# Layer 3's slice attention on one Trainium2 core: two projections, a softmax and the weighted sums, run as one phase over 25 blocks

## The chip, the cores and the metric

The kernel is one program on one core of a Trainium2 chip. The metric is device time in microseconds (us) from a whole execution; lower is better. The program computes four layers of a network on a graph of 3125 nodes with 256 features each, and the change touches only the last part of the last layer. All numbers are float32.

## The reference, cut to what matters

The part that is changed is the slice attention of layer 3, on the normalised node features `x` (3125 x 256):

```
fx_mid = x @ W_fx + b_fx                       # 3125 x 512, as 8 heads of 64
x_mid  = x @ W_x  + b_x                        # 3125 x 512, as 8 heads of 64
temp = clip(temperature, 0.1, 5.0)             # one per head
slice_weights = softmax((x_mid @ W_slice + b_slice) / temp)   # per node and head, over 64 slices
slice_norm  = slice_weights summed over the nodes
slice_token = (slice_weights^T @ fx_mid) / (slice_norm + 1e-05)   # per head 64 x 64
... small attention among the 64 slices of a head, giving out_slice ...
out = (slice_weights @ out_slice) @ W_out + b_out
```

## The kernel before, in words

The 3125 nodes lie as T = 25 blocks of P = 125 rows. X holds them in SBUF, 256 columns to a block. Layer 3's attention is `ffn3`, the last thing but the store of the result. It is a row of phases. A phase (`Phase`) is a piece of program for all engines that ends with a barrier of all engines, so nothing of one phase lies beside anything of the next. The order is:

- `row_stats`: mean and scale of each row.
- `load_many`: SP (SyncE) issues the loads of W_fx (WF), b_fx (bF, one row) and b_out, and waits for them.
- `ffn3_weights`: five more loads, then W_x, W_slice and the temperature are multiplied into one 256 x 512 matrix WS and one row bS, so that a block's logits are one product.
- `project` with WS: writes the logits of all blocks to SW (125 x 12800).
- `project` with WF: writes the features of all blocks to FX, 129 columns to each pair of heads, with the last one left free.
- `softmax3`: over the whole of SW at once, five VectorE instructions (DVE in the profile) and one exponential on ScalarE (ACT).
- `ffn3_tokens`: the free columns of FX are set to 1, then four products to a block, one for each pair of heads, add the weighted sums of features over all 25 blocks in four PSUM banks (the column of ones gives slice_norm). DVE divides by it, and writes tok.
- `ffn3_attention`, and a last `project` that multiplies SW by the result and adds to X.

In `project` the engines work one behind the other on a block. ACT normalises it (xt, L596), TensorE (PE) transposes it in two halves (pT, L620), DVE copies the transpose to SBUF (xT, L668), PE multiplies it by the weights in two halves (pO, L629) and DVE adds the bias on the way out of PSUM (L686). The buffers are five deep, and PE transposes two blocks ahead of the product. The bias row is spread over 125 partitions once, by a product with ones (L610) and a copy (L653). Each engine takes its instructions in the order of the code; semaphores alone tie the engines to each other.

A float32 product of 512 columns stands in the trace as two MATMUL records, a transpose as one. So a block's product of two halves shows as x4, its two transposes as x2, and its four products in the tokens phase as x8.

Of the kernel before, what the change touches and what calls it, by code (L numbers as in the profile page):

```python
# [8 lines left out]
ALU = mybir.AluOpType  # L9
ACT = mybir.ActivationFunctionType  # L10
AX = mybir.AxisListType.X
# [4 lines left out]
D = 256  # L16
T = 25
P = N // T
KD = D // 128
# [23 lines left out]
class Phase:  # L43
# [36 lines left out]
    def sb(self, name, shape, dt=F32):  # L80
        return self.stack.enter_context(self.nc.sbuf_tensor(f"{self.name}_{name}", shape, dt))
# [46 lines left out]
def over(ap, shape):  # L128

    return ap.unsqueeze(2).to_broadcast(shape)  # L130
# [2910 lines left out]
H3 = 8  # L3041
G3 = 64
IN3 = H3 * G3
HP = H3 // 2
FXW = HP * 129
# [46 lines left out]
                                   over(tr[0:1, :], [1, H3, G3]), ALU.mult))  # L3092


def softmax3(nc, L, pairs):

    rows, runs = pairs
    with Phase(nc, "soft3") as ph:
        s_ch, s_v, s_e = ph.sem("ch"), ph.sem("v"), ph.sem("e")
        m = ph.sb("m", [rows, runs])  # L3100
        l3 = L[:].rearrange("p (r g) -> p r g", g=G3)
        sh = [rows, runs, G3]
        with nc.Block() as block:

            @block.vector
            def _(v):
                ch = Chain(v, s_ch)
                ch(v.tensor_reduce(m[:], l3, AX, ALU.max))
                ch(v.tensor_tensor(l3, l3, over(m[:], sh), ALU.subtract))
                v.sem_inc(s_v, 1)  # L3110
                v.wait_ge(s_e, 1)
                ch(v.tensor_reduce(m[:], l3, AX, ALU.add))
                ch(v.reciprocal(m[:], m[:]))
                ch(v.tensor_tensor(l3, l3, over(m[:], sh), ALU.mult))

            @block.scalar
            def _(act):
                act.wait_ge(s_v, 1)
                act.activation(L[:], L[:], ACT.Exp).then_inc(s_e, 1)


def ffn3_tokens(nc, C, SW, FX, tok):

    with Phase(nc, "tok3") as ph:
        s_one, s_ch, s_all = ph.sem("one"), ph.sem("ch"), ph.sem("all")
        rn = ph.sb("rn", [128, HP])
        pS = ph.ps("pS", HP)
        with nc.Block() as block:

            @block.tensor  # L3130
            def _(pe):
                pe.wait_ge(s_one, 1)

                for t in range(T):
                    for p in range(HP):
                        a, b = t * IN3 + p * 128, t * FXW + p * 129
                        last = pe.matmul(pS[p][:, 0:129], SW[:, a:a + 128], FX[:, b:b + 129], start=(t == 0),
                                         stop=(t == T - 1))
                last.then_inc(s_all, 1)

            @block.vector
            def _(v):
                ch = Chain(v, s_ch)
                v.memset(FX[:].rearrange("p (n c) -> p n c", c=129)[:, :, 128:129], 1.0).then_inc(s_one, 1)
                v.wait_ge(s_all, 1)
                for p in range(HP):
                    ch(v.tensor_scalar(rn[:, p:p + 1], pS[p][:, 128:129], 1e-5, None, ALU.add))
                ch(v.reciprocal(rn[:], rn[:]))
                for p in range(HP):
                    for b in (0, 64):  # L3150
                        ch(v.tensor_scalar(tok[b:b + 64, p * G3:(p + 1) * G3], pS[p][b:b + 64, b:b + 64],
                                           rn[b:b + 64, p:p + 1], None, ALU.mult))


def ffn3_attention(nc, C, tok, wq, wk, wv, wo, V):
# [118 lines left out]
def ffn3(nc, C, X, rstd, nbias, dr):  # L3274
    with ExitStack() as st:
        sb = lambda n, s: st.enter_context(nc.sbuf_tensor(f"f3_{n}", s, F32))
        SW, V, bo = sb("SW", [P, T * IN3]), sb("V", [128, HP * D]), sb("bo", [1, D])
        row_stats(nc, X, rstd, nbias, 1e-5)
        with ExitStack() as s2:
            sc = lambda n, s: s2.enter_context(nc.sbuf_tensor(f"f3_{n}", s, F32))  # L3280
            FX, WS, bS = sc("FX", [P, T * FXW]), sc("WS", [128, KD * IN3]), sc("bS", [1, IN3])
            WF, bF, tok = sc("WF", [128, KD * IN3]), sc("bF", [1, IN3]), sc("tok", [128, HP * G3])
# [119 lines left out]
```

## Time and profile before

| | |
|---|---|
| Median of 3 runs | 7406.46 us (7404.74 to 7411.48) |
| The profiled execution's own time | 7418.86 us |
| Its span in the profile | 7417.1 us |
| Busy PE, DVE, ACT, POOL over the whole span | 58%, 52%, 33%, 46% |
| Mean granted TensorE clock | 0.766 of 2.4 GHz |

The shares of busy time are means over some sixty phases with different limits, so they say little of this change. What counts is the last 380 us of the span. They are read with the view by stretches and in order of time. In a row of the timeline the first number is the start in us from the span's start and the second the time until the last of the named instructions ends; in square brackets stands how long the engine had been idle, and what released it. A matmul's end is modelled, so the start of the next instruction on PE tells more than the end of the last.

### The profile page before, as it was taken

Reading aid. Unit: us, or ns where it says so; the run is one execution under the profiler, and the core shown is the slowest. Engines: PE = TensorE matmul, PEld = TensorE weight load, DVE = VectorE, ACT = ScalarE, POOL = GpSimd, SP = SyncE. Lnnn points to the kernel's source line nnn. Section 1 sums busy time; section 2 is a strip of 40 time slices with the busy share of each in tenths; the row PEclk is TensorE's granted clock in tenths of the full one; section 3 lists DMA queues with packets and bytes.
Section 4 is the critical chain, followed back from the end, with each engine's and each line's share of the span. In section 5 each row is a group of like instructions: output and inputs, shape, how many; then the busy total and the mean of one; then the engine's idle time right before and its main releaser. Section 6 shows DMA issues by size and latency. Waiting matters only on the chain. (4 is left out here: it accounts for less than half of the span.)

```text
span 7417.1 us, 77235 instructions
## 1 busy us (share of the span) xinstructions
PE 4288.0 (58%) x16520; PEld 2981.9 (40%) x16521; DVE 3885.5 (52%) x9082; ACT 2449.0 (33%) x7319; POOL 3396.3 (46%) x3234
## 2 busy tenths in 40 slices
PE   1002766293688588866994000377599956666366
PEld 1001443252444344444663000366477734454234
DVE  7123777204666666543112788766621147776752
ACT  1002555111344244422331455333333324444121
POOL 4777776102477377600113677577500008886000
PEclk8555666596899799957996555688789968888677
DMA  3104222221466455521002200255400015555000
GB/s 108 36 20 45 51 51 38 68 84 48 145 209 210 109 158 160 150 74 55 30 30 51 17 2 2 65 151 151 100 18 8 9 49 192 196 190 168 6 3 21
DMA packets 450797, 608.01 MB, mean 82 GB/s; under 512 B 263755, under 2 KB 338438, under 8 KB 436375
## 3 DMA queue, kind: packets, MB, share of 16 engines
q0 software_dynamic: 146816, 293.58, 15.3%
q1 hardware_dynamic: 303641, 310.81, 13.4%
q8 instruction: 101, 1.65, 0.1%
q14 instruction: 239, 1.96, 0.1%
HBM read 464.58 MB, written 139.39 MB: 81 GB/s over the span
## 5 line engine op out<-in xcount | busy, mean ns | idle before, releaser
L1190 POOL DMA_INDIRECT conv_G<-table,hdr x880 | 833.2, 947 | 511.4 <-POOLq L62 224.1
L2805 POOL DMA_INDIRECT sum_G<-table,hdr x440 | 600.7, 1365 | 909.0 <-POOLq L62 775.2
L1314 PE MATMUL conv_pS<-conv_G,conv_OH 128*125 128x256 f32 x1760 | 553.3, 418 | 261.9 <-issue 154.1
L1264 DVE TENSOR_TENSOR g_acc<-conv_pS,g_acc 125x256 f32 x880 | 371.8, 423 | 415.0 <-PE conv_pS L1314 410.7
L1217 ACT ACTIVATE conv_G<-conv_G,hdr 128x256 f32<-128x256 f32 x880 | 418.2, 503 | 419.0 <-DMA conv_G<-table,hdr 415.8
L2162 POOL DMA_INDIRECT max_G<-tscore,hdr x440 | 439.6, 999 | 229.3 <-issue 135.9
L823 POOL DMA_INDIRECT att_G<-table,hdr x440 | 475.1, 1080 | 144.7 <-issue 138.7
L2348 POOL DMA_INDIRECT sum_G<-table,hdr x440 | 437.5, 994 | 193.6 <-issue 133.1
L499 POOL DMA_INDIRECT sorted_rows<-front_pay,front_sl x416 | 416.4, 1001 | 209.2 <-issue 126.5
L1314 PEld LDWEIGHTS conv_pS<-conv_G,conv_OH 128*125 128x125 f32 x1760 | 293.1, 193 | 519.6 <-issue 303.3
L2834 PE MATMUL sum_pS<-sum_M,sum_OH 128*125 128x256 f32 x880 | 312.2, 440 | 287.3 <-DVE g_acc L2883 265.4
L1017 PE MATMUL att_pS<-att_Wt,att_OH 128*125 128x261 f32 x880 | 385.3, 597 | 156.6 <-DVE att_Wt L898 141.3
L2819 ACT ACTIVATE sum_PQ<-sum_PQ,hdr 128x64 f32<-128x64 f32 x1320 | 321.1, 333 | 443.6 <-DVE sum_PQ L2864 443.6
L2175 ACT ACTIVATE max_msk<-max_pen,g_U 128x125 f32<-128x125 f32 x880 | 302.8, 392 | 332.0 <-DVE max_pen L2206 323.4
L2186 PE MATMUL max_pS<-ident,max_large 128*125 128x128 f32 x100 | 17.6, 325 | 632.6 <-DVE max_large L2220 631.1
L620 PE MATMUL project_pT<-ident,project_xt 125*128 125x125 f32 x750 | 178.2, 336 | 343.5 <-DVE project_xt L662 175.9
L1017 PEld LDWEIGHTS att_pS<-att_Wt,att_OH 128*125 128x125 f32 x880 | 235.4, 289 | 272.7 <-issue 168.0
L2400 PE MATMUL sum_pS<-sum_Wt,sum_OH 128*125 128x260 f32 x880 | 294.9, 482 | 65.1 <-DVE sum_Wt L2441 64.9
L1000 PE MATMUL att_pT<-ident,att_gm 128*4 128x128 f32 x55 | 22.9, 416 | 533.0 <-DVE att_gm L866 533.0
L2365 ACT ACTIVATE sum_Wt<-sum_G,sum_Wt 128x64 f32<-128x64 f32 x880 | 216.0, 333 | 348.3 <-DMA sum_G<-table,hdr 348.3
L2834 PEld LDWEIGHTS sum_pS<-sum_M,sum_OH 128*125 128x125 f32 x880 | 177.6, 215 | 363.0 <-DVE g_acc L2883 269.9
L987 ACT ACTIVATE att_Wt<-att_M,att_Wt 128x64 f32<-128x64 f32 x1320 | 321.1, 334 | 0.1
(535 smaller groups left out, 10297.4 us busy)
## 6 DMA issues: line engine op xcount, KB each, us to landing
paths<-conv_TP SPq DMA_DIRECT2D x55, 1024.0 KB, 4.7
sum_TW<-paths SPq DMA_DIRECT2D x55, 1024.0 KB, 6.1
sum_OH<-onehots SPq DMA_DIRECT2D x110, 500.0 KB, 3.6
onehots<-conv_OH SPq DMA_DIRECT2D x55, 500.0 KB
exp_w<-in_L_ffn_w SPq DMA_DIRECT2D x16, 1024.0 KB
f_W<-in_L_ffn_W SPq DMA_DIRECT2D x16, 1024.0 KB, 9.4
conv_G<-table,hdr POOLq DMA_INDIRECT x880, 2.9
sum_G<-table,hdr POOLq DMA_INDIRECT x880, 3.7
```

The costliest lines, as they stand in the source:

```text
L499: pool.indirect_dma_start(out=sorted_rows, out_offset=bass.IndirectOffsetOnAxis(ap=sls[j][0:lanes, t:t + 1], axis=0), in_=pays[j][0:lanes, ...
L823: pool.indirect_dma_start(out=G[g % 2][:, t * F0:(t + 1) * F0], out_offset=None, in_=table, in_offset=bass.IndirectOffsetOnAxis(ap=hdr[:, ...
L987: done = act.activation(w3[:, t, h * A0:h * A0 + HD], messages(g)[:, t, 0:HD], ACT.Copy, scale=w3[:, t, h * A0 + HD:(h + 1) * A0])
L1017: pe.matmul(pS[k % RP][0:P, 0:S0], OH[g % 2][:, t * P:(t + 1) * P], weighted(g)[:, t, :], start=True, stop=True).then_inc(s_mm, 1)
L1190: pool.indirect_dma_start(out=G[u][:], out_offset=None, in_=table, in_offset=bass.IndirectOffsetOnAxis(ap=hdr[:, k * HB + SRC:k * HB + SRC ...
L1217: act.activation(G[u][:], G[u][:], ACT.Copy, scale=hdr[:, k * HB + WGT:k * HB + WGT + 1]).then_inc(s_wg, 1)
L1264: v.tensor_tensor(a, pS[k % RP][0:P, 0:D], a, ALU.add).then_inc(s_acc, 1)
L1314: pe.matmul(pS[k % RP][0:P, 0:D], OH[g % 2][:, u * P:(u + 1) * P], G[u][:], start=True, stop=True).then_inc(s_mm, 1)
L2162: pool.indirect_dma_start(out=G[g % 2][:, t * NH:(t + 1) * NH], out_offset=None, in_=tscore, in_offset=bass.IndirectOffsetOnAxis(ap=hdr[:, ...
L2348: pool.indirect_dma_start(out=G[g % 3][:, t * D:(t + 1) * D], out_offset=None, in_=table, in_offset=bass.IndirectOffsetOnAxis(ap=hdr[:, k ...
L2805: pool.indirect_dma_start(out=G[g % 3][:, t * GW:t * GW + D], out_offset=None, in_=table, in_offset=bass.IndirectOffsetOnAxis(ap=hdr[:, k ...
L2834: pe.matmul(pS[k % RP][0:P, 0:D], oh, rows(M, g, D)[:, t, :], start=True, stop=False)
```

## The change

`softmax3` and `ffn3_tokens` are gone, and so are the two calls of `project` ahead of them. One new phase, `ffn3_slices`, does all four jobs block by block, written out for the 25 blocks without loops. It leaves the arithmetic on blocks as it was, with one exception: b_fx isn't added to each block's features. It is multiplied by slice_norm / (slice_norm + 1e-05) and added once, to tok. For that it is loaded as bfb, spread over partitions in eight pieces of 64 x 64. The features now leave PSUM on ACT instead of DVE.

```diff
-            project(nc, C, X, rstd, nbias, w=WS, F=IN3, brow=bS[:], out=SW)
-            project(nc, C, X, rstd, nbias, w=WF, F=IN3, brow=bF[:], out=FX, pieces=HP)
-            softmax3(nc, SW, (P, T * H3))
-            ffn3_tokens(nc, C, SW, FX, tok)
+            ffn3_slices(nc, C, X, rstd, nbias, WS, bS[:], WF, bfb, SW, FX, tok)
...
-                           (bF[:], dr["b_fx"].unsqueeze(0)), (bo[:], dr["b_out"].unsqueeze(0))])
+                           (bo[:], dr["b_out"].unsqueeze(0))]
+                      + [(bfb[b * G3:(b + 1) * G3, p * G3:(p + 1) * G3],
+                          dr["b_fx"][(2 * p + b) * G3:(2 * p + b + 1) * G3].unsqueeze(0).to_broadcast([G3, G3]))
+                         for p in range(HP) for b in range(2)])
...
+def ffn3_slices(nc, C, X, rstd, nbias, WS, bS, WF, bfb, SW, FX, tok):
+    RX = 2
+    LATE = 2
...
+        xt = ph.ring("xt", RX, [P, D])
+        xT = ph.ring("xT", RX, [128, KD * P])
...
+        pT, pL, pF, pS = ph.ps("pT"), ph.ps("pL", 2), ph.ps("pF"), ph.ps("pS", HP)
...
+            def _(act):
+                def normal(t):
+                    if t >= RX:
+                        act.wait_ge(s_tr, t + 1 - RX)
+                    act.activation(xt[t % RX][:], X[:, t * D:(t + 1) * D], ACT.Identity, ...).then_inc(s_norm, 1)
+                for t in range(RX):
+                    normal(t)
+                act.wait_ge(s_one, 1)
+                for t in range(T):
+                    act.wait_ge(s_mf, t + 1)
+                    act.activation(FX[...], pF[0][0:P, :]..., ACT.Copy).then_inc(s_fe, 1)
+                    if t + RX < T:
+                        normal(t + RX)
+                    act.wait_ge(s_v, t + 1)
+                    act.activation(SW[block t], SW[block t], ACT.Exp).then_inc(s_e, 1)
...
+            def _(pe):
+                def turn(t):
+                    pe.wait_ge(s_norm, t + 1)
+                    if t:
+                        pe.wait_ge(s_ev, t)
+                    (two transposes into pT, the last .then_inc(s_tr, 1))
+                def logits(t):
+                    pe.wait_ge(s_ev, t + 1)
+                    if t >= 2:
+                        pe.wait_ge(s_lo, t - 1)
+                    (two products with WS into pL[t % 2], the last .then_inc(s_ml, 1))
+                def features(t):
+                    if t:
+                        pe.wait_ge(s_fe, t)
+                    (two products with WF into pF, the last .then_inc(s_mf, 1))
+                def tokens(t):
+                    pe.wait_ge(s_sw, t + 1)
+                    pe.wait_ge(s_fe, t + 1)
+                    (four products of SW and FX into pS[0..3])
...
+                turn(0)
+                for t in range(T):
+                    if t + 1 < T:
+                        turn(t + 1)
+                    logits(t)
+                    features(t)
+                    if t >= LATE:
+                        tokens(t - LATE)
+                for t in range(T - LATE, T):
+                    last = tokens(t)
+                last.then_inc(s_all, 1)
...
+                def turned(t):     # copy pT to xT: waits s_tr, and s_mf of block t - RX; gives s_ev
+                def shifted(t):    # add bias to pL[t % 2] into SW (s_lo), reduce max, subtract it (s_v); waits s_ml
+                def weights(t):    # waits s_e: reduce sum, reciprocal, multiply (s_sw)
+                turned(0)
+                for t in range(T):
+                    if t + 1 < T:
+                        turned(t + 1)
+                    if t:
+                        weights(t - 1)
+                    shifted(t)
+                weights(T - 1)
+                v.wait_ge(s_all, 1)
+                (4 copies of 128 x 1, add, reciprocal, multiply, 4 products of 128 x 64 by a scalar,
+                 8 scalar_tensor_tensor of 64 x 64 into tok)
```

In this diff the lines in round brackets and the three comments on DVE's helpers stand for code of the same content.

The change moves instructions on PE. The first listing is PE's order in the loop body of the first projection before (L620 are transposes, L629 products with WS; the rows between are register work).

```order
-L620 MATMUL project_pT<-ident,project_xt 128x125 x2
-L626 REGISTER_ALU
-L629 MATMUL project_pO<-f_WS,project_xT 125x512 x2
-L618 REGISTER_ALU
-L620 MATMUL project_pT<-ident,project_xt 128x125 x2
-L629 MATMUL project_pO<-f_WS,project_xT 125x512 x2
```

Before, the products of features and of tokens stood in later phases. The second listing is PE's order in the new phase from block 1 on (L3144 transposes, L3155 logits, L3163 features, L3172 tokens).

```order
+L3144 MATMUL slice_65_pT<-ident,slice_65_xt 128x125 x2
+L3155 MATMUL slice_65_pL<-f_WS,slice_65_xT 125x512 x2
+L3163 MATMUL slice_65_pF<-f_WF,slice_65_xT 125x512 x2
+L3144 MATMUL slice_65_pT<-ident,slice_65_xt 128x125 x2
+L3155 MATMUL slice_65_pL<-f_WS,slice_65_xT 125x512 x2
+L3163 MATMUL slice_65_pF<-f_WF,slice_65_xT 125x512 x2
+L3172 MATMUL slice_65_pS<-f_FX,f_SW 128x129 x4
```

Here one transposed block serves both products, and only the tokens of block t - 2 stand between the features of block t and the transposes of block t + 2.

The third listing is ACT's order at the start of the new phase (L3122 normalises a block, L3130 copies the features of a block out of PSUM, L3135 is the exponential).

```order
+L3122 ACTIVATE slice_65_xt<-X,nbias,rstd 125x256 x2
+L3130 ACTIVATE f_FX<-slice_65_pF 125x4x128
+L3122 ACTIVATE slice_65_xt<-X,nbias,rstd 125x256
+L3135 ACT_TABLE_LOAD
+L3135 ACTIVATE f_SW<-f_SW 125x512
+L3130 ACTIVATE f_FX<-slice_65_pF 125x4x128
+L3122 ACTIVATE slice_65_xt<-X,nbias,rstd 125x256
+L3135 ACTIVATE f_SW<-f_SW 125x512
```

The normalisation of block t + 2 now stands behind the copy of block t's features; before, ACT did nothing else in a projection. There is one table load, at the first exponential, as before.

The last listing is SP's, in `load_many`.

```order
 L739 DMA f_WF<-in_L_ffn_W_fx 128x2x512
-L739 DMA f_bF<-in_L_ffn_b_fx 1x512
 L739 DMA f_bo<-in_L_ffn_b_out 1x256
+L739 DMA f_bfb<-in_L_ffn_b_fx 64x64 x8
```

One issue goes and eight come, ahead of the wait that ends the phase.

## Rows read from the trace of the kernel before

**Rows 1.** The busy-time view by stretches: us, busy and count per engine, clock, DMA
```profile
7077.00:7123.00 46.00, 45.36 (x138) 21.02 (x136) 23.82 (x47) 9.96 (x17) 0.00 (x0) 1.00 0.00 0
7177.00:7245.00 68.00, 0.00 (x0) 0.00 (x0) 55.49 (x6) 12.15 (x2) 0.00 (x0) 0.51 0.00 0
7245.00:7271.00 26.00, 24.87 (x200) 24.68 (x200) 0.55 (x4) 0.00 (x0) 0.00 (x0) 0.90 0.01 2
```

**Rows 2.** Order of time in the first projection, all engines: start, us, what
```profile
7078.14 0.38 PE L620 MATMUL project_pT<-ident,project_xt 125*128 125x125 f32 x2
...
7078.35 1.88 PE L629 MATMUL project_pO<-f_WS,project_xT 128*125 128x512 f32 x4
7078.47 0.69 DVE L686 TENSOR_TENSOR f_SW<-project_pO,project_bias 125x512 f32 x1 [0.95 <-PE project_pO L629]
7078.69 0.60 ACT L596 ACTIVATE project_xt<-X,nbias,rstd 125x256 f32 x1 [1.33 <-PE project_pT L620]
...
7079.07 0.41 DVE L668 COPY project_xT<-project_pT 128x250 f32<-128x250 f32 x1
...
7080.07 0.38 PE L620 MATMUL project_pT<-ident,project_xt 125*128 125x125 f32 x2
```

**Rows 3.** Order of time, softmax to the end of the tokens phase
```profile
7215.91 13.48 DVE L3112 TENSOR_REDUCE soft_m<-f_SW 125x200 f32<-125x12800 f32 x1 [10.99 <-ACT f_SW L3119]
...
7271.50 2.52 DVE L3151 TENSOR_SCALAR f_tok<-tok_pS,tok_rn 64x64 f32<-64x64 f32 x8
```

**Rows 4.** Order of time at the start of the first projection
```profile
7067.12 0.68 DVE L3090 TENSOR_TENSOR f_bS<-w_pB,w_tr 1x512 f32<-1x512 f32 x1
...
7069.01 2.57 ACT L596 ACTIVATE project_xt<-X,nbias,rstd 125x256 f32 x5 [28.50 <-PEq L606]
...
7071.11 0.69 DVE L653 COPY project_bias<-project_pO 125x512 f32<-125x512 f32 x1 [3.31 <-PE project_pO L610]
...
7072.02 1.07 DVE L668 COPY project_xT<-project_pT 128x250 f32<-128x250 f32 x3 [0.22 <-DVE project_bias L653]
...
7072.57 3.77 PE L629 MATMUL project_pO<-f_WS,project_xT 128*125 128x512 f32 x4
...
7076.42 1.88 PE L629 MATMUL project_pO<-f_WS,project_xT 128*125 128x512 f32 x4
```

**Rows 5.** Groups by line, ACT, whole span: busy us, mean ns of one
```profile
L1883 ACT ACTIVATE exp_h<-exp_pH 128x512 f32<-128x512 f32 x56 | 34.0, 608 | 41.8 <-PE exp_pH L1930 41.7
```

**Rows 6.** Groups by line, DVE, the last 418 us
```profile
L3248 DVE TENSOR_REDUCE att_m<-att_at 128x4 f32<-128x256 f32 x1 | 0.4, 419 | 0.0
```

**Rows 7.** Order of time on PE in layer 3's neighbour sum, behind a stall
```profile
6369.84 0.70 PE L2834 MATMUL sum_pS<-sum_M,sum_OH 128*125 128x256 f32 x2 [0.33 <-DVE g_acc L2883]
6370.38 0.59 PE L2836 MATMUL sum_pS<-sum_PQ,sum_OH 128*125 128x256 f32 x2
```

**Rows 8.** Order of time in layer 2's gate product, ACT to PE
```profile
5938.73 0.27 ACT L2647 ACTIVATE exp_gT<-exp_pHa 8x125 f32<-8x125 f32 x1 [5.98 <-PE exp_pHa L2606]
...
5939.05 0.69 PE L2608 MATMUL exp_pY<-exp_bo,exp_gT 8*125 8x256 f32 x2 [0.35 <-ACT exp_gT L2647]
```

**Rows 9.** The busy-time view: neighbour sum, and layer 2's gate product
```profile
6375.00:6380.00 5.00, 2.91 (x14) 2.17 (x13) 4.08 (x7) 0.33 (x2) 4.09 (x4) 1.00 0.83 320
5950.00:5985.00 35.00, 28.16 (x56) 10.48 (x56) 8.03 (x19) 4.77 (x18) 0.00 (x0) 0.50 0.00 0
```

**Rows 10.** Order of time of layer 3's loads: SPq is SP's DMA queue
```profile
7042.79 0.23 SPq L739 DMA_DIRECT2D f_bo<-in_L_ffn_b_out  x1
...
7048.16 0.59 SPq L3064 DMA_DIRECT2D w_wl<-in_L_ffn_W_slice  x1
7048.79 0.44 SPq L3065 DMA_DIRECT2D w_bl<-in_L_ffn_b_slice  x1
7049.27 0.36 SPq L3066 DMA_DIRECT2D w_tr<-in_L_ffn_temperature  x1
7052.34 0.17 DVE L3083 TENSOR_SCALAR w_tr<-w_tr 128x8 f32<-128x8 f32 x1 [11.27 <-DMA w_tr<-in_L_ffn_temperature]
```

More of the change, by code:

```diff
@@ L3092, in _, with heads @@
                                    over(tr[0:1, :], [1, H3, G3]), ALU.mult))
[L3095 to L3102, printed above, removed]
-        with nc.Block() as block:
[L3105 to L3114, printed above, removed]
+def ffn3_slices(nc, C, X, rstd, nbias, WS, bS, WF, bfb, SW, FX, tok):
+    RX = 2
+    LATE = 2
+    with Phase(nc, "slice3") as ph:
+        s_norm, s_tr, s_ev, s_b, s_ml, s_mf, s_lo, s_fe, s_v, s_e, s_sw, s_one, s_all, s_ch, s_m, s_d = (
+            ph.sem(n) for n in ("norm", "tr", "ev", "b", "ml", "mf", "lo", "fe", "v", "e", "sw", "one", "all", "ch", "m", "d"))
+        xt = ph.ring("xt", RX, [P, D])
+        xT = ph.ring("xT", RX, [128, KD * P])
+        bias = ph.sb("bias", [P, IN3])
+        m = ph.ring("m", 2, [P, H3])
+        r = ph.ring("r", 2, [P, H3])
+        nm, rn, add = ph.sb("nm", [128, HP]), ph.sb("rn", [128, HP]), ph.sb("add", [128, HP * G3])
+        pT, pL, pF, pS = ph.ps("pT"), ph.ps("pL", 2), ph.ps("pF"), ph.ps("pS", HP)
+        sh = [P, H3, G3]
+        def heads(t):
+            return SW[:, t * IN3:(t + 1) * IN3].rearrange("p (h g) -> p h g", g=G3)
+        with nc.Block() as block:
@@ L3116, in _ @@
             @block.scalar
             def _(act):
[L3118 to L3128, printed above, removed]
+                def normal(t):
+                    if t >= RX:
+                        act.wait_ge(s_tr, t + 1 - RX)
+                    act.activation(xt[t % RX][:], X[:, t * D:(t + 1) * D], ACT.Identity, bias=nbias[:, t:t + 1],
+                                   scale=rstd[:, t:t + 1]).then_inc(s_norm, 1)
@@ L3130, in _ @@
             @block.tensor
             def _(pe):
-                pe.wait_ge(s_one, 1)
-                for t in range(T):
+                def turn(t):
+                    pe.wait_ge(s_norm, t + 1)
+                    if t:
+                        pe.wait_ge(s_ev, t)
+                    for c in range(KD):
+                        last = pe.transpose(pT[0][:, c * P:(c + 1) * P], xt[t % RX][:, c * 128:(c + 1) * 128],
+                                            C["ident"][0:P, 0:P])
+                    last.then_inc(s_tr, 1)
@@ new lines, in logits @@
+                def logits(t):
+                    pe.wait_ge(s_ev, t + 1)
+                    if t == 1:
+                        pe.wait_ge(s_b, 2)
+                    if t >= 2:
+                        pe.wait_ge(s_lo, t - 1)
+                    for c in range(KD):
+                        last = pe.matmul(pL[t % 2][0:P, :], xT[t % RX][:, c * P:(c + 1) * P], WS[:, c * IN3:(c + 1) * IN3],
+                                         start=(c == 0), stop=(c == KD - 1))
+                    last.then_inc(s_ml, 1)
@@ new lines, in features @@
+                def features(t):
+                    if t:
+                        pe.wait_ge(s_fe, t)
+                    for c in range(KD):
+                        last = pe.matmul(pF[0][0:P, :], xT[t % RX][:, c * P:(c + 1) * P], WF[:, c * IN3:(c + 1) * IN3],
+                                         start=(c == 0), stop=(c == KD - 1))
+                    last.then_inc(s_mf, 1)
+                def tokens(t):
+                    pe.wait_ge(s_sw, t + 1)
+                    pe.wait_ge(s_fe, t + 1)
@@ L3138, in _ @@
                                          stop=(t == T - 1))
+                    return last
+                pe.matmul(pL[1][0:P, :], C["ones"][0:1, 0:P], bS, start=True, stop=True).then_inc(s_b, 1)
+                turn(0)
[8 more added lines that the diff above has]
+                    last = tokens(t)
                 last.then_inc(s_all, 1)
@@ new lines, in shifted @@
+                def shifted(t):
+                    v.wait_ge(s_ml, t + 1)
+                    v.tensor_tensor(SW[:, t * IN3:(t + 1) * IN3], pL[t % 2][0:P, :], bias[:], ALU.add).then_inc(s_lo, 1)
+                    v.wait_ge(s_lo, t + 1)
+                    ch(v.tensor_reduce(m[t % 2][:], heads(t), AX, ALU.max))
+                    v.tensor_tensor(heads(t), heads(t), over(m[t % 2][:], sh), ALU.subtract).then_inc(s_v, 1)
+                def weights(t):
+                    v.wait_ge(s_e, t + 1)
+                    ch(v.tensor_reduce(r[t % 2][:], heads(t), AX, ALU.add))
+                    ch(v.reciprocal(r[t % 2][:], r[t % 2][:]))
+                    v.tensor_tensor(heads(t), heads(t), over(r[t % 2][:], sh), ALU.mult).then_inc(s_sw, 1)
@@ L3148, in _ @@
+                ch(last)
+                ch(v.tensor_scalar(rn[:], nm[:], 1e-5, None, ALU.add))
                 ch(v.reciprocal(rn[:], rn[:]))
+                ch(v.tensor_tensor(nm[:], nm[:], rn[:], ALU.mult))
+                for p in range(HP):
+                    last = v.tensor_scalar(add[:, p * G3:(p + 1) * G3], bfb[:, p * G3:(p + 1) * G3], nm[:, p:p + 1], None,
+                                           ALU.mult)
+                ch(last)
                 for p in range(HP):
                     for b in (0, 64):
-                        ch(v.tensor_scalar(tok[b:b + 64, p * G3:(p + 1) * G3], pS[p][b:b + 64, b:b + 64],
-                                           rn[b:b + 64, p:p + 1], None, ALU.mult))
+                        ch(v.scalar_tensor_tensor(tok[b:b + 64, p * G3:(p + 1) * G3], pS[p][b:b + 64, b:b + 64],
+                                                  rn[b:b + 64, p:p + 1], add[b:b + 64, p * G3:(p + 1) * G3], ALU.mult,
+                                                  ALU.add))
```

14 lines of the change are left out of this document (12 added, 2 removed).

## The prediction, made before the changed kernel ran

> **What bounds the kernel now.** The view by stretches comes first, since the change lies in one piece of the program [rows 1]. The first projection keeps PE busy for 45.36 of 46 us at the full granted clock: PE sets its time, and the second projection repeats it from 7123. In the softmax, 7177 to 7245, PE does nothing, DVE works 55.49 us and ACT 12.15 us, one behind the other. In the tokens phase PE works 24.87 of 26 us. So each of the four phases has one busy engine, and their times add up. The order of time gives the ends of this piece: WS and bS are ready at 7067.12 + 0.68 = 7067.80 [rows 4], and tok is written at 7271.50 + 2.52 = 7274.02 [rows 3]. These **206.2 us** are what the new phase replaces. What lies ahead and behind stays, but for the loads (below).
>
> Next I read one block of a projection [rows 2]. Transposes start at 7078.14, the products at 7078.35, the next transposes at 7080.07: transposes hold PE for 0.21 us, the two halves of a product for 1.72. The result of the product before is taken by DVE at 7078.47, 0.33 behind the start of PE's next instruction; ACT, which waits for the transposes, starts at 7078.69, 0.34 behind 7078.35. I take this hand-over as 0.33.
>
> **PE's work on a block.** The tokens' 24.87 us ran at a mean clock of 0.90 [rows 1]: 24.87 x 0.90 / 25 = 0.90 a block at the full one. New block: transposes 0.21 (once, not twice), logits 1.72, features 1.72, tokens 0.90, together **4.55 us**. If PE never waited, that would be the period.
>
> **DVE's work on a block.** 512 columns out of PSUM take 0.69, and the next instruction starts 0.60 behind the first where it needn't wait for it (7078.47 to 7079.07) [rows 2]. For 512 columns in SBUF I go between 256 at 0.419 [rows 6] and 12800 at 13.48 [rows 3]: 1.04 ns a column, so 0.69 again. A chained one costs 0.72, with 0.03 for the semaphore (an estimate; 0 to 0.1 changes nothing here). Copy of transposes 0.41 at most, reduce 0.72, reciprocal of 8 columns about 0.2 (a small operation took 0.17 [rows 10]), multiply 0.60, add 0.72, reduce 0.72, subtract 0.60: 3.97 us. The fixed parts that 25 small instructions pay, where the softmax had one large, are in this; the whole is less than PE's 4.55 and lies beside it.
>
> **ACT's place in the ring.** On this step the forecast rests. Let F be the moment at which PE is through with the features of block t. PE does tokens(t-2) until F + 0.90, and then wants to transpose block t+2. Its xt is written by the normalisation that stands behind the copy of features(t) in ACT's order. That copy starts at F + 0.33. The nearest row for it, 512 columns out of PSUM by ACT, says 0.61 [rows 5]. Five normalisations in a row took 2.57, each 0.60 long [rows 4, 2]: (2.57 - 0.60) / 4 = 0.49 apart, so ACT starts the next 0.10 before the last ends. So xt is ready at F + 0.33 + 0.51 + 0.60 = F + 1.44. PE starts 0.05 later, as behind ACT's copy that ended at 5939.00 [rows 8]. It has stood still for 0.59 us. Behind a stall the first pair of matmuls takes 0.70 where the next takes 0.59 [rows 7]: 0.10 more. Then 0.21 + 1.72 + 1.72 to the next F. Period: 1.49 + 0.10 + 3.65 = **5.24 us**.
>
> Does DVE's chain fit in? exp(t) runs on ACT from F + 1.34 to 1.95 (0.61 as the copy; the logits of t were ready long before). DVE copies the transposes of t+2, which PE ends at F + 1.80, from 2.13 to 2.54, then does weights(t) until 4.0 and shifted(t+1) until 6.2, which is 0.9 behind the next F. exp(t+1) can't start before 1.3 behind it, so DVE is 0.4 early. What is queued behind DVE's wait for a transpose is this softmax work, and it has that slack. Tokens come two blocks late and find their weights ready.
>
> **Start.** Bias product and bias copy stay: the copy starts at 7071.11 as before, the first xT copy at 7072.02 [rows 4]. New: pT is single, so the transposes of block 1 wait for that copy (7072.4) and take about 0.45 on the cold clock; the first product starts at 7072.9 instead of 7072.57. Cold, it takes 3.4 (7072.57 plus 3.77, less the drain of 0.33), to 7076.3, where PE's clock had risen before, too: the product at 7076.42 takes 1.88 like all later ones. Features(0) end at 7078.1. From 7067.80 that is 10.3 us. The table load of the exponential (before: one as well) falls in block 0 and is caught up by the slack.
>
> **Middle.** 24 x 5.24 = 125.8 us to the end of features(24).
>
> **Tail**, counted from there: copy of features at 0.33; exp(24) starts at 0.84 and ends at 1.45; DVE's sum, reciprocal and product 1.5 to 3.15; PE's tokens(24) from 3.2 with 0.10 and 0.90 to 4.2; DVE starts at 4.55. Its end: seven small operations, some 1.1 us at 0.17 or less; four products of 64 columns, 0.7; eight that write tok, 2.52 as before [rows 3]. 4.3 us, so 8.9 in all.
>
> Sum: 10.3 + 125.8 + 8.9 = 145.0 us in place of 206.2: **61.2 less**.
>
> **The loads.** Seven more issues of SP stand ahead of a wait with a barrier. An issue of 64 rows took 0.59, with the next one 0.63 behind (7048.16, 7048.79); the small spread one 0.36 [rows 10]. I take 0.5: 8 x 0.5, less 0.36 for the one that goes, is **3.6 us more** (ends: 8 x 0.36 - 0.36 = 2.5, and 8 x 0.63 - 0.36 = 4.7). From an end of issue to the work behind its landing passes 7052.34 - 7049.63 = 2.7 us [rows 10], which stays. Nothing covers this: WF's 512 KB landed, by that 2.7, in the same wait, and `ffn3_weights` can't start its loads earlier.
>
> Net: 57.6 us. The profiled execution's own time was 7418.86, 12.4 above the median of 7406.46; I take the same difference from both: 7361.3 for such an execution, **7349 us** for the median, 0.78% less.
>
> **Rivals.** (a) *PE never waits.* If the hand-over and ACT's two instructions fit in the 0.90 of the tokens, the period is 4.55: 24 x 0.69 = 16.6 less, 7332. For it: the tokens could take longer than 0.90. Against: 0.33 + 0.51 + 0.60 has a row for each piece.
>
> (b) *DVE or ACT sets a longer period.* DVE's ring holds the wait for exp: if its softmax instructions or ACT's are 10 to 15% longer, with PSUM and SBUF in use by all engines at once, exp comes late, the slack of 0.4 is gone, and the period is 5.8 to 5.9: 24 x 0.65 = 16 more, 7365.
>
> (c) *PE's clock stays at 1.2 GHz.* It is the one that makes the kernel slower. PE's work on a block would be 2 x 4.55 = 9.1, ACT's ring 1.49 + 0.10 + 7.3 = 8.9, so 9.1 is the period: 24 x 3.86 = 93 us more, plus 5 in start and tail, so 7349 + 98 = 7447, 0.55% slower. It turns the sign if over 59% of the blocks run cold (57.6 / 98). For it: in layer 2's gate product the engine is busy 28.16 of 35 us, with a gap to every block, and the clock is 0.50 throughout [rows 9]. Against: those products have 8 rows. In the neighbour sum, with 128 rows as here, PE is busy for only 2.91 of 5 us and the clock is 1.00 [rows 9], and in the new phase PE is busy for 87% of a period (4.55 / 5.24).
> The Trainium skill has this rival as a rule: TensorE: Matmul & The Clock Gate, in the section on a second HAM failure mode, tells of a kernel in which short idle times between groups of matmuls made the clock swing between its levels, and its throughput fell. By it the time lies between 7349 and 7447, as the share of cold blocks has it; of the two rows it fits the gate product, and the neighbour sum with its longer gaps speaks against it.
>
> (d) *The gain is lost, but no more.* If between 43 and 74% of the blocks ran cold, the result would stand within 15 us of before ((57.6 - 15) / 98 and (57.6 + 15) / 98). It needs (c) in part, with the clock going up and down.
>
> **Numbers.** Forecast 0.70, (a) 0.10, (b) 0.12, (c) 0.04, (d) 0.04. The range holds the forecast's own spread, 24 x 0.2 for the period and 4 for loads, start and tail, and reaches to (a) and (b): 7333 to 7367. A measurement of this kernel tells about 0.2%, 15 us, from no change. Faster by more: 0.93; within: 0.03; slower by more: 0.04.
>
> **What would show it.** After: one phase of 145 us from the end of DVE's write of bS to the last write of tok; L3163 every 5.24 us; PE idle about 0.6 us ahead of L3144, released by ACT's xt L3122; L3130 at 0.61; PE clock 1.00 from block 1 on; DVE busy about 4.2 us a block; SP's eight issues of bfb at 0.36 to 0.63. The forecast is wrong if the clock falls, if PE waits for DVE (L3201, pT or the weights) rather than ACT, or if the wait behind the loads grows by over 5 us.

## The result, and the profile after

The changed kernel took a median of 7310.56 us over 9 runs, against 7406.46 for the kernel before over 9; the ratio is 0.9894, with a 95% interval of 0.987 to 0.9918. So it is faster, as forecast, but the time lies below the range of 7333 to 7367, and 96 us below the median before instead of 57.6. The profiled execution of the change took 7348.02 us, with a span of 7346.4.

The runs of both kernels fall in two groups some 40 us apart, whatever the change: of the 49 runs of the kernel before that stand beside this and the later runs, 17 lie between 7357 and 7386, the others between 7400 and 7425. The last part of the experiments shows which stage makes them. The kernel's own gain is therefore read first inside the profile, from fixed points.

The view by stretches of the changed kernel (us, then busy and count of PE, PEld, DVE, ACT, POOL, then clock, DMA) answers to [rows 1]. The stretches are: the loads and the product of the weights, the start, blocks 1 to 24, and the tail.

```profile
7041.00:7064.00 23.00, 13.19 (x64) 8.68 (x64) 2.44 (x5) 0.00 (x0) 0.00 (x0) 0.50 0.13 25
7064.00:7073.00 9.00, 7.94 (x14) 3.15 (x14) 3.03 (x6) 1.09 (x2) 0.00 (x0) 0.60 0.00 1
7073.00:7193.00 120.00, 111.74 (x414) 60.98 (x414) 92.50 (x168) 39.67 (x72) 0.00 (x0) 1.00 0.00 1
7193.00:7203.00 10.00, 3.55 (x26) 2.92 (x24) 6.72 (x24) 1.23 (x2) 0.00 (x0) 0.90 0.01 2
```

In 7073 to 7193 PE is busy for 111.74 of 120 us at the full clock, and DVE works 92.50 us and ACT 39.67 us beside it. In [rows 1] DVE and ACT did the softmax while PE stood still.

The order of time of one block of the new phase, which answers to [rows 2]: L3172 are the tokens, L3130 the copy of the features, L3122 the normalisation, L3135 the exponential, L3144 the transposes, L3155 the logits, L3163 the features.

```profile
7103.44 1.06 PE L3172 MATMUL slice_pS<-f_FX,f_SW 125*128 125x129 f32 x8
...
7103.64 0.60 ACT L3130 ACTIVATE f_FX<-slice_pF 125x512 f32<-125x512 f32 x1 [3.44 <-PE slice_pF L3163]
7104.13 0.59 ACT L3122 ACTIVATE slice_xt<-X,nbias,rstd 125x256 f32<-125x256 f32 x1
7104.62 0.62 ACT L3135 ACTIVATE f_SW<-f_SW 125x512 f32<-125x512 f32 x1
...
7104.77 0.43 PE L3144 MATMUL slice_pT<-ident,slice_xt 125*128 125x125 f32 x2 [0.28 <-ACT slice_xt L3122]
...
7105.04 1.88 PE L3155 MATMUL slice_pL<-f_WS,slice_xT 128*125 128x512 f32 x4
...
7106.76 1.88 PE L3163 MATMUL slice_pF<-f_WF,slice_xT 128*125 128x512 f32 x4
...
7108.48 1.06 PE L3172 MATMUL slice_pS<-f_FX,f_SW 125*128 125x129 f32 x8
```

PE is through with the features at 7103.44. ACT's copy starts at 7103.64, its normalisation at 7104.13, and PE's transposes at 7104.77, released by that normalisation after 0.28 us of idle time. Tokens to tokens are **5.04 us** (7103.44 to 7108.48). The view of waits between 7073 and 7197 has the same wait for all blocks (engine and line, what it waited for, us in total, times, longest).

```profile
DVE slice_xT L3201 <- PE slice_pT L3144: 22.1, 22, 1.2
...
PE slice_pT L3144 <- ACT slice_xt L3122: 8.3, 23, 1.2
```

The ends of the piece, which answer to [rows 3, 4], again in order of time:

```profile
7062.73 0.68 DVE L3090 TENSOR_TENSOR f_bS<-w_pB,w_tr 1x512 f32<-1x512 f32 x1
```

```profile
7189.12 1.06 PE L3172 MATMUL slice_pS<-f_FX,f_SW 125*128 125x129 f32 x8
...
7193.44 1.95 PE L3172 MATMUL slice_pS<-f_FX,f_SW 125*128 125x129 f32 x16
...
7195.95 0.69 DVE L3214 TENSOR_TENSOR f_SW<-f_SW,slice_r 125x512 f32<-125x512 f32 x1
...
7196.70 1.16 PE L3172 MATMUL slice_pS<-f_FX,f_SW 125*128 125x129 f32 x8 [1.30 <-DVE f_SW L3214]
7197.90 0.36 DVE L3226 COPY slice_nm<-slice_pS 128x1 f32<-128x1 f32 x4 [1.25 <-PE slice_pS L3172]
...
7199.68 2.52 DVE L3237 SCALAR_TENSOR_TENSOR f_tok<-slice_pS,slice_rn,slice_add 64x64 f32<-64x64 f32 x8
```

From 7063.41 (end of the write of bS) to 7202.20 (end of the last write of tok) are **138.8 us**, in place of 206.2. The loads of the changed kernel answer to [rows 10]:

```profile
7034.09 0.30 SPq L739 DMA_DIRECT2D f_bo<-in_L_ffn_b_out  x1
7034.44 4.96 SPq L739 DMA_DIRECT2D f_bfb<-in_L_ffn_b_fx  x8
7042.10 0.65 SPq L3062 DMA_DIRECT2D w_wx<-in_L_ffn_W_xT  x1
```

Eight issues take 4.96 us. The table sets the terms of the sum against what they measured.

| Term | Forecast, us | Measured, us |
|---|---|---|
| Start: bS to the end of features(0) | 10.3 | 9.7 (to 7073.12) |
| Middle: 24 blocks | 125.8 (5.24 each) | 120.3 (5.04 each; the last, with no transposes, 4.32) |
| Tail | 8.9 | 8.8 (7193.44 to 7202.20) |
| The new phase | 145.0 | 138.8 |
| Instead of | 206.2 | 206.2 (205.4 in a second profile of the kernel before) |
| Loads, from the write of nbias to that of bS | +3.6 | +4.0 (26.7 to 30.7); +3.6 between the second profiles of both (27.3 to 30.9) |
| Behind the piece | 0 | +1.1 (143.1 to 144.2); +0.1 between the second profiles (144.6 to 144.7), so not the change's |
| The change | -57.6 | -62.4 (from the write of nbias to the end of the span: 376.0 to 313.7); -63.0 between the second profiles (377.3 to 314.3) |

"Second profiles" are those of the two repeats below. The other 8.3 us between the two spans (7417.1 and 7346.4) had arisen before the write of nbias, in code that is the same.

### The profile page after: what moved, and what is told of

It is laid out like the page before. It is cut to its first block and busy times, and to the rows that moved or that the text cites. A ratio compares the mean times of both kernels' runs of the same rounds, so it can differ in the third digit from the quotient of the medians.

```text
span 7346.4 us, 76812 instructions
## 1 busy us (share of the span) xinstructions
PE 4271.7 (58%) x16468; PEld 2969.5 (40%) x16469; DVE 3876.6 (53%) x9157; ACT 2449.2 (33%) x7343; POOL 3396.0 (46%) x3234
## 5 line engine op out<-in xcount | busy, mean ns | idle before, releaser
L823 POOL DMA_INDIRECT att_G<-table,hdr x440 | 475.2, 1080 | 144.8 <-issue 138.7
L620 PE MATMUL project_pT<-ident,project_xt 125*128 125x125 f32 x650 | 158.0, 343 | 345.0 <-DVE project_xt L662 176.1
```

What stands on the lines that cost most here:

```text
L823: pool.indirect_dma_start(out=G[g % 2][:, t * F0:(t + 1) * F0], out_offset=None, in_=table, in_offset=bass.IndirectOffsetOnAxis(ap=hdr[:, ...
```

## The experiments

Theory A is that of the prediction: PE waits for ACT's copy and normalisation, the softmax and the tokens' wait lie beside PE's products, and nothing else in the kernel changes. The rivals are that other stages became faster too (B), that DVE's ring lies just behind ACT's (C), and that the shared transposes and saved barriers are the gain (D). In the diffs below, index expressions are shortened, and lines in round or square brackets stand for code.

### The changed kernel again

> The changed kernel once more, nothing altered. The time from DVE's write of bS to the last write of tok was 206.2 us before and 138.8 us in the first profile of the change; with 4.0 us more for the loads and 1.1 us more behind, the change itself is worth about 62 us. Theory A: the rest of the measured difference is a spread of the executions that both kernels have, in code that the change does not touch; then this piece is again 138.8 us (within 0.5), and of the timed runs of both kernels some fall near 7307 or 7367 and some near 7348 or 7411. Rival B: the change speeds up other stages too; then the stages ahead of layer 3's attention are shorter in this profile than in those of the kernel before by some 20 us, whichever run is looked at.

Measured: 138.7 us for the piece and 30.9 for the loads' stretch; from the write of nbias to the end 314.3. The median of 6 runs was 7315.8, the ratio 0.9898 (0.9866 to 0.993). Its profiled execution took 7313.24, 34.8 less than the first one, and none of that lies in the changed piece. Four of the six runs lie between 7308 and 7317, two at 7350 and 7355. Rival B would have the code ahead of nbias faster, which is the same in both kernels. In the two profiles without b_p (below), where the groups are gone, nbias is written at 6966.2 in the kernel before and at 6966.8 in the changed one, so B is out. That is what A said; what makes the two groups is found below.

### The normalisation first

```diff
                 for t in range(T):
+                    if t + RX < T:
+                        normal(t + RX)
                     act.wait_ge(s_mf, t + 1)
                     act.activation(FX[block t], pF[0], ACT.Copy).then_inc(s_fe, 1)
-                    if t + RX < T:
-                        normal(t + RX)
```

> ACT normalises block t + 2 ahead of the copy of the features of block t, not behind it. Theory A (PE waits for ACT's copy and normalisation, 0.28 us and a cold start of 0.06 to each block): the wait before L3144 vanishes, the period falls from 5.04 to PE's own work of 4.55, and the piece from 138.8 to 127 or 128 us. Rival C (DVE's ring with the exponential bounds just behind it): the period falls to 4.8 only, with PE now waiting for DVE, and the piece takes 133 us.

Measured: the piece took 125.7 us (7057.50 to 7183.16), 13.1 less, and 1 to 2 us less than expected, since the first two periods, with no tokens yet, are 3.65 us each (features end at 7067.39, 7071.04 and 7074.69). The stretches of its profile and some of its rows:

```profile
7073.00:7175.00 102.00, 102.00 (x405) 58.53 (x404) 89.87 (x162) 38.24 (x67) 0.00 (x0) 1.00 0.00 1
```

```profile
7101.95 1.06 PE L3172 MATMUL slice_pS<-f_FX,f_SW 125*128 125x129 f32 x8
...
7102.15 0.60 ACT L3132 ACTIVATE f_FX<-slice_pF 125x512 f32<-125x512 f32 x1 [0.77 <-PE slice_pF L3163]
...
7102.84 0.38 PE L3144 MATMUL slice_pT<-ident,slice_xt 125*128 125x125 f32 x2
...
7104.54 0.41 DVE L3201 COPY slice_xT<-slice_pT 128x250 f32<-128x250 f32 x1
...
7106.49 1.06 PE L3172 MATMUL slice_pS<-f_FX,f_SW 125*128 125x129 f32 x8
...
7108.93 0.41 DVE L3201 COPY slice_xT<-slice_pT 128x250 f32<-128x250 f32 x1
...
7109.05 0.63 ACT L3135 ACTIVATE f_SW<-f_SW 125x512 f32<-125x512 f32 x1 [1.76 <-DVE f_SW L3208]
...
7153.23 0.42 DVE L3201 COPY slice_xT<-slice_pT 128x250 f32<-128x250 f32 x1 [0.28 <-PE slice_pT L3144]
```

PE is busy for 102.00 of 102 us. From tokens to tokens are 4.54 us (7101.95 to 7106.49), its own work and nothing else. In the changed kernel the place of the normalisation in ACT's order was what held PE. C is out as it was priced, since the period is not 4.8. But DVE's ring with the exponential does lie close behind: its copies of the transposes come 4.39 us apart (7104.54 to 7108.93) while it makes up what the table load cost it at the start, 0.15 under PE's period, and only from near 7150 on does it wait for PE (7153.23). So a block shortened on PE by more than 0.15 us would wait for DVE (an estimate). The four runs had a median of 7336.02 (ratio 0.9898, interval 0.9857 to 0.9939), which can't tell 13 us beside the two groups. The profile can.

### The normalisation first, and the loads in the phase

```diff
-  load_many(nc, [WF, bo] + [eight pieces of bfb])
+  load_many(nc, [WF, bo])
 ...
+            @block.sync                      # in the new phase
+            def _(sp):
+                (the eight dma_start of bfb, each .then_inc(s_d, 16))
 ...
+                v.wait_ge(s_d, 16 * 2 * HP)  # DVE, ahead of the products with bfb in the tail
```

> As the one with the normalisation first, and the eight loads of bfb are issued by SP at the start of the new phase instead of ahead of the wait in the load phase. Theory A: their eight issues of 0.64 us stand alone on the path, so the stretch from nbias to bS falls from 30.7 to about 25.6 us (26.7 before, with one more issue of 0.36 and its gap), and nothing waits for them later; together with the other edit 16.5 us less than the changed kernel. Rival: they delay something else, as the loads of the attention phase, and give back part.

```profile
6984.86 0.30 SPq L739 DMA_DIRECT2D f_bo<-in_L_ffn_b_out  x1
6989.03 0.67 SPq L3062 DMA_DIRECT2D w_wx<-in_L_ffn_W_xT  x1
```

```profile
7010.97 4.95 SPq L3121 DMA_DIRECT2D f_bfb<-in_L_ffn_b_fx  x8
```

Measured: from nbias to bS 26.6 us (6983.50 to 7010.08), 4.1 less than in the changed kernel, and not the 5 that I expected. The next phase's first load comes 3.87 us behind the end of the issue of bo (6985.16 to 6989.03), while in the changed kernel it came 2.70 behind the end of bfb's issues (7039.40 to 7042.10). In the kernel before it came 3.75 behind bo's (7043.02 to 7046.77). So without bfb it is most likely the landing of WF's 512 KB that ends the wait, here as in the kernel before, and about 1 us of issues is hidden under it; that is inferred from these distances, no run shows it apart. The eight issues run from 7010.97 to 7015.92, beside the start of block 0, and no row shows a wait for them. The piece took 125.9. From nbias to the end are 296.5 us, 79.5 less than before and 17.2 less than with the change. The median of 6 runs is 7295.92, the ratio to the kernel before 0.9874 (0.9839 to 0.991). By the fixed points of its one profile this version beats both.

### The softmax and the tokens apart again

```diff
     (in ffn3_slices)
-                    act.wait_ge(s_v, t + 1)
-                    act.activation(SW[block t], SW[block t], ACT.Exp).then_inc(s_e, 1)
-                    if t >= LATE:
-                        tokens(t - LATE)
-                    (DVE: reduce max and subtract in shifted, all of weights)
     (in ffn3)
             ffn3_slices(...)
+            softmax3(nc, SW, (P, T * H3))
+            ffn3_tokens(nc, C, SW, FX, tok, bfb)
```

> The two projections share one phase, with one transposed block for both and the features copied by ACT, but the softmax and the tokens run behind it as two phases, as before (the late addition of b_fx stays). Theory A (the gain is the softmax and the tokens' wait lying beside PE's products, not the sharing of transposes): the projections take about 9.7 + 24 x 5.04 = 131 us, since the same ring of ACT bounds them with tokens or without; the softmax phase adds 68 and the tokens 30.5, so the piece takes 229 us, 23 more than before, and the kernel is 27 us slower than before. Rival D (sharing transposes and the barriers saved are most of the gain): the piece takes under 190 us and the kernel is faster than before.

```profile
7065.00:7180.00 115.00, 87.93 (x229) 36.14 (x228) 25.36 (x46) 24.92 (x46) 0.00 (x0) 1.00 0.00 0
```

```profile
7101.89 0.60 ACT L3130 ACTIVATE f_FX<-slice_pF 125x512 f32<-125x512 f32 x1 [3.96 <-PE slice_pF L3161]
7102.38 0.59 ACT L3122 ACTIVATE slice_xt<-X,nbias,rstd 125x256 f32<-125x256 f32 x1
...
7103.03 0.43 PE L3142 MATMUL slice_pT<-ident,slice_xt 125*128 125x125 f32 x2 [1.17 <-ACT slice_xt L3122]
...
7103.30 1.88 PE L3153 MATMUL slice_pL<-f_WS,slice_xT 128*125 128x512 f32 x4
```

Measured: the piece took 227.3 us (7056.62 to 7283.96), 21 more than before, and from nbias to the end 402.0, 26 more than before and 88 more than the change. The runs say the same less sharply: a ratio of 1.0026 (0.9999 to 1.0053). PE is busy for 87.93 of 115 us; it now waits 1.17 us for ACT in each block (7103.03), since no tokens fill that time, and a period is as long as in the changed kernel (5.04, copies of features at 7101.89 and 7106.93). The three phases are 131, 68 and 29 us long with what lies between them. So sharing the transposes (0.21 us a block) and dropping a phase of projection give back less than ACT's order costs. Barriers are not the gain either: DVE stands still for 1.06 us from one phase to the next (ahead of L3262 at 7255.01), so the three that the change saves are worth some 3 us (an estimate). D is out: the gain is the 68 us of softmax that lie beside PE's products, and the tokens' 25, nearly all of which fit in the time that PE would otherwise wait for ACT.

### The loops of the kernel before, written out

The measured period was 0.20 short of the forecast. Most of it is in the hand-over from PE to ACT: 0.20 (7103.44 to 7103.64), where [rows 2] gave 0.33. In the kernel before the last five blocks of a projection are written out, and there its own trace has the short one:

```profile
7116.83 0.38 PE L620 MATMUL project_pT<-ident,project_xt 125*128 125x125 f32 x2
...
7117.03 0.69 DVE L686 TENSOR_TENSOR f_SW<-project_pO,project_bias 125x512 f32<-125x512 f32 x1 [0.92 <-PE project_pO L629]
```

```diff
-                with v.Fori(0, T // U - 1) as i:
+                for i in rounds(v, 0, T // U - 1, flat):
                     group(i, False)
```

> The kernel before, with the two 512-wide projections of layer 3's attention written out as 25 blocks instead of loops of five; nothing else. Theory (the hand-over from PE to DVE or ACT was 0.33 us in the loops because a wait there compares with a register, and is 0.20 where the wait is on a constant, as in the new phase and in the last five blocks of the old loops): from the start of PE's next instruction to DVE's L686 0.20 in all blocks, and 0.20 to ACT's L596; the block's period stays 1.93 us, since PE sets it, so the piece loses less than 2 us of 206.2. Rival (the 0.33 belongs to the transposes or to the queue's depth and not to the loop): the hand-over stays 0.33.

With `flat`, `rounds` is a plain `range` and the loop is written out; the same edit is made on PE and ACT, and `flat` is set for both 512-wide projections alone. The order of time in the projection that is written out (L629 transposes, L638 products, L695 and L605 what were L686 and L596):

```profile
7096.11 0.38 PE L629 MATMUL project_pT<-ident,project_xt 125*128 125x125 f32 x2
...
7096.31 0.69 DVE L695 TENSOR_TENSOR f_SW<-project_pO,project_bias 125x512 f32<-125x512 f32 x1 [0.92 <-PE project_pO L638]
7096.33 1.88 PE L638 MATMUL project_pO<-f_WS,project_xT 128*125 128x512 f32 x4
7096.53 0.60 ACT L605 ACTIVATE project_xt<-X,nbias,rstd 125x256 f32<-125x256 f32 x1 [1.33 <-PE project_pT L629]
```

Both hand-overs are 0.20 (7096.11 to 7096.31, 7096.33 to 7096.53). The block's period stays 1.93 (7096.11 to 7098.04), and the piece took 205.4 us, as in the second profile of the kernel before, with its loops. So the loop form adds 0.13 us to the hand-over; it is hidden in a projection, where PE is never waited for, and would add to each period in ACT's ring, where PE waits for the copy (argued, not run). That it is the comparison with a register, and not another part of the loop, wasn't tried apart. The median of 8 runs was 7410.32, the ratio 1.0004 (0.9978 to 1.003).

### The kernel before again

> The kernel before once more, for one more profile. The piece from the write of bS to the last write of tok is 206.2 us again, within 0.5. If layer 1's last projection runs at the full clock in it, its own time is near 7370; at half, near 7413.

Measured: 205.4 us for the piece, 0.8 less than in the first profile and not within the 0.5 that I expected, so lengths of the piece agree to about 1 us; 7415.25 for the execution. Its layer 1 projection ran at half the clock, as in the first profile, so it belongs to the upper group as expected of such a one.

### What makes the two groups

The eight profiles with b_p in place come in two kinds, which differ by about 40 us in one stage: layer 1's last projection (`project` with Wp and the bias row b_p, `brow=bp`, near 3185), which the change doesn't touch. It is slow in six (the kernel before, twice, the change, the normalisation first, the softmax apart, the loops written out) and fast in two (the changed kernel again, and the version with both edits). First the kernel before, by stretches and in order of time (L629 the products of a block, L632 the row of ones with the bias):

```profile
3190.00:3205.00 15.00, 15.00 (x36) 8.39 (x34) 3.56 (x9) 2.83 (x5) 0.00 (x0) 0.50 0.00 1
```

```profile
3184.46 1.74 PE L620 MATMUL project_pT<-ident,project_xt 125*128 125x125 f32 x6 [29.14 <-ACT project_xt L596]
...
3189.45 1.91 PE L629 MATMUL project_pO<-g_Wp,project_xT 128*125 128x256 f32 x4
3191.30 1.21 PE L632 MATMUL project_pO<-g_bp,ones 1*125 1x256 f32 x2
...
3192.91 1.91 PE L629 MATMUL project_pO<-g_Wp,project_xT 128*125 128x256 f32 x4
```

And the changed kernel in its second profile:

```profile
3190.00:3205.00 15.00, 15.00 (x67) 9.15 (x66) 6.40 (x18) 4.80 (x8) 0.00 (x0) 1.00 0.00 0
```

```profile
3181.63 1.74 PE L620 MATMUL project_pT<-ident,project_xt 125*128 125x125 f32 x6 [29.10 <-ACT project_xt L596]
...
3188.01 1.03 PE L629 MATMUL project_pO<-g_Wp,project_xT 128*125 128x256 f32 x4
3188.97 0.69 PE L632 MATMUL project_pO<-g_bp,ones 1*125 1x256 f32 x2
...
3189.86 1.03 PE L629 MATMUL project_pO<-g_Wp,project_xT 128*125 128x256 f32 x4
```

PE is recorded busy for 15.00 of 15 us in both, at a granted clock of 0.50 in one (1.2 GHz) and 1.00 in the other (2.4 GHz). A block takes 3.46 us and 1.85 us; 25 blocks are 86 and 46 us. What PE did before is alike: in both it comes out of 29.1 us without work at 0.50 and takes the same instructions in the same order; in the one the clock is 0.61 over 3184 to 3186 and 1.00 from 3186 on, in the other it stays at 0.50. The mean clock of each run fits this: in the kernel before 0.770 to 0.775 in the lower group and 0.766 to 0.771 in the upper, in the changed one 0.774 to 0.778 and 0.769 to 0.773. To tell whether this is all, the 25 products of one row were left out of this projection, in both kernels, so that the bias isn't added:

```diff
-        project(nc, C, Y, rstd, nbias, w=Ws["Wp"], F=D, brow=bp[:], add_to=X)
+        project(nc, C, Y, rstd, nbias, w=Ws["Wp"], F=D, add_to=X)
```

> The kernel before without b_p in layer 1's last projection (25 products of a row of ones with the bias are left out, and so the bias). In the profiles at hand this projection, which the change doesn't touch, took 3.46 us a block at a granted clock of 0.50 in four executions and 1.85 at 1.00 in two, with PE busy throughout in both: 40 us between them, and the executions of both kernels fall in two groups 40 us apart. Theory A (this projection alone makes the groups): with the products of one row gone, the stage lies at one clock, the two groups become one, and all runs lie within 10 us or so; if it is the full clock the median is near 7355. Rival: the groups stay 30 to 45 us apart, since it isn't these products that keep the clock down, or since another stage makes them.

> The changed kernel without b_p in layer 1's last projection, to be set against the kernel before with the same cut. Theory A: the difference of the two medians is the change alone, 62 us less (60 to 65), without the share of each group in it. Rival B (the change makes other stages faster too): 78 to 96 us less, as the ratio and the medians of the first comparison had it.

```profile
3190.00:3205.00 15.00, 15.00 (x85) 12.74 (x84) 10.57 (x28) 7.21 (x12) 0.00 (x0) 1.00 0.00 0
```

Measured: the clock is 1.00 there in both profiles. The 12 runs of the kernel before lie between 7336.24 and 7367.58, median 7350.22; the 6 of the changed kernel between 7281.65 and 7297.47, median 7288.66. The gap of 40 us is gone, while the 23 runs of the kernel before with b_p that were taken beside them fall in both groups (10 and 13). The 12 still spread over 31 us and not the 10 that I expected, as wide as the lower group alone had been (7357 to 7386). The two medians differ by **61.6 us** (53 to 72 by drawing the runs anew, an estimate), as A had it (60 to 65), and not by the 78 to 96 of B. Each piece in these profiles has its old length: 205.5 and 138.7.

With b_p in place, the same follows group by group: the upper group of the kernel before had its median at 7412.96 (19 of its first 26 runs), that of the change at 7349.0 (6 of 15): 64.0 less. The lower ones were at 7370.35 (7 of 26) and 7309.69 (9 of 15): 60.7 less. With all 49 runs of the kernel before (medians 7411.4 and 7373.2) it is 62.4 and 63.5.

## Why the prediction was wrong, point by point

**What bounds the kernel, and what the change is worth.** Right. The four phases were one behind the other; the new one is set by PE, at the full clock, and its wait for ACT's normalisation. The sum was 57.6 us; the profile has 62.4, and the pair without b_p 61.6.

**ACT's place in the ring.** The mechanism was right: PE idle ahead of L3144, released by L3122 in 23 blocks of 25, and gone when L3122 goes first. The size was off: 5.24 forecast, 5.04 measured, with PE waiting for 0.43 us behind the tokens' 0.90 where 0.59 was forecast (the profile's 0.28 counts from the modelled end of the tokens, 1.06). The mis-sized term is the hand-over of 0.33, which measured 0.20; it was read off a loop and used for code that is written out. The rest: copy to normalisation 0.49, not 0.51; the normalisation 0.59, not 0.60; and transposes behind the stall 0.27, not 0.31. Together 0.20 a block, 4.8 us. Another 0.7 is the last period (4.32), which has no transposes to wait for and was counted like the others. I had even had the better row: the last blocks of the old projection are written out.

**DVE.** Its chain fits in, as worked out: the exponential of a block starts at 7104.62, and DVE's subtraction for it had ended 0.40 before (7103.53 and 0.69), the 0.4 of the forecast. Without ACT's wait PE never waits (4.54 against 4.55 forecast for its work). Rival (b) did not happen: the softmax instructions took 0.69 and 0.62 and not 10 to 15% more. The slack is small, though, as the 4.39 of the normalisation-first run shows.

**Start, tail, loads.** 9.7 for 10.3 (the first product began 4.7 behind bS and not 5.1, and took 3.25 and not 3.4), 8.8 for 8.9, and 4.0 or 3.6 for 3.6. The last is right by luck: an issue of bfb took 0.62, near the upper end that I gave it (0.63), and the prediction had WF's 512 KB landed in 2.7 us, a figure read from a small load, and so missed that its landing hides about 1 us of issues, which made up for it.

**The step that failed: "I take the same difference from both".** The forecast's absolute time took the median of three runs as the kernel's time. Those three, and the profile, all lay in the upper group, with layer 1's projection at 1.2 GHz in the profile. Of the nine runs of the kernel before seven lay in the upper group, and of the nine of the changed kernel five in the lower one, so the median changed group as well: of the 96 us some 62 are the change and some 34 the change of group. Against the upper group alone the forecast of 7349 meets the measured 7349.0, in part by luck: the change was worth 5 us more than the forecast, and the three runs had lain 5 below the upper group's median (7406.46 and 7411.4). The range was built from this change's own rivals only, and put a spread between executions elsewhere in the program at nothing. It is 40 us. The profile could have named the stage: a view by stretches near 3200 has PE busy throughout and the clock at 0.50. Three runs within 7 us of each other could not show that it is sometimes fast. A range for the median of a kernel with two groups has to hold both: the nine runs lie from 7306 to 7355.

**The clock, rivals (c) and (d).** They did not happen in the new phase: 1.00 over 120 us with a wait of 0.28 in each block, and 1.00 also with waits of 1.17 (the softmax apart). The Trainium skill's TensorE: Matmul & The Clock Gate, in the section on a second HAM failure mode, has short idle times between groups of matmuls as a reason for a clock that swings. The trace doesn't agree for these products. It does show the two levels where PE is never idle.

The Trainium skill's TensorE: Matmul & The Clock Gate, in its part on the HAM clock gate, says that a busy engine is granted the full clock. In layer 1's projection the record has PE busy throughout and the clock at 0.50 for 86 us in one execution, and at 1.00 in another, so here the measurement decides: a PE that is recorded busy throughout was not enough for the full clock.

## What to carry to other kernels

Where phases with different busy engines stand one behind another, fusing them by block is worth the time of the engines that fit beside the busiest one; then look at the order in which a side engine serves the next block and drains the last, since that order alone cost PE 0.5 us in each block here. Time a hand-over in code of the same form, loop or written out. Before forecasting an absolute median, look at all runs and at stages whose granted clock is low under a full PE: a group of executions 40 us apart is larger than most single changes, and fixed points inside two profiles tell the change from it.

## What the runs showed of the hardware

- The same projection ran at 1.2 GHz from end to end in some executions, and in others at 2.4 GHz from 3186 on, some 4 us behind its start, with PE recorded busy 15.00 of 15 us in both: 3.46 and 1.85 us a block. Without its one-row products it ran at 2.4 GHz in both profiles taken, and the 40 us between the groups were gone. Whether it is these products as such or the shorter stage without them was not tried apart. Why an execution comes out one way or the other, and whether the change bears on it (17 of 49 runs before in the lower group, 9 of 15 after), stays open.
- From PE's next instruction to the start of the DVE or ACT instruction that waits for the last one: 0.33 us in a loop of five blocks, 0.20 where the same code is written out.
- Eight spread loads of 64 x 64 issued by SP: 4.96 us, 0.62 each.
- A 512-column copy out of PSUM on ACT took 0.60 us, and the next ACT instruction started 0.49 behind it.
